# Text norms of a cosine attention as rows on all partitions, instead of columns that are spread later

**Profiler page.** The page is one execution under the profiler, slowest core; times in us unless marked ns, Lnnn a source line. Parts: engine busy times, 40 slices in busy tenths (PEclk is TensorE's granted clock), DMA queues, the critical chain, the costliest instruction groups (busy, mean ns, idle before and its releaser), DMA issues.

```text
span 548.9 us, 13032 instructions
## 1 busy us (share of the span) xinstructions
PE 525.2 (96%) x4164; PEld 341.2 (62%) x4164; DVE 399.9 (73%) x892; ACT 307.0 (56%) x592; POOL 249.1 (45%) x242
## 2 busy tenths in 40 slices
PE   5988999999899999999899999999999999999994
PEld 3667778465565656566566667666666656556562
DVE  0387898867888776666888888888888845587765
ACT  3546777752246655454677777777777743233221
POOL 3001313145068777764534434434443006777771
PEclk9999999999999999999999999999999999999999
DMA  8997776568014210102233333333434212655452
GB/s 202 324 383 262 236 248 204 182 203 276 2 48 165 59 40 0 40 4 77 78 98 117 108 100 106 112 103 99 116 106 107 61 59 78 183 161 156 147 161 77
DMA packets 53436, 72.55 MB, mean 132 GB/s; under 512 B 8048, under 2 KB 43440, under 8 KB 53376
## 3 DMA queue, kind: packets, MB, share of 16 engines
q1 hardware_dynamic: 44048, 51.23, 28.9%
q0 software_dynamic: 8608, 17.91, 12.4%
q10 hardware_dynamic: 720, 2.62, 1.4%
HBM read 49.64 MB, written 22.09 MB: 131 GB/s over the span
## 4 chain that ended last, share of the span: by engine, by line
PE 76%; DVE 9%; DMA 6%; issue 3%; ACT 3%; SPq 1%; POOL 1%; DVEq 0%; POOLq 0%; ACTq 0%
PE bank L1478 23%; PE bank L1574 17%; PE bank L1499 11%; PE bank L1600 9%; PE bank L1584 4%; DMA ROWS<-yrow,posi 4%; PE bank L1558 3%; DMA X<-in_x 2%; PE bank L1373 2%; DVE st L847 2%; PE bank L1339 2%; DVE X L1101 1%; PE bank L1353 1%; PE bank L1361 1%; DVE G L1113 1%
## 5 line engine op out<-in xcount | busy, mean ns | idle before, releaser
L1478 PE MATMUL bank<-XTC,WS 128*128 128x512 f16 x768 | 176.3, 379 | 1.6 <-DVE WS L925 1.0
L566 POOL DMA_INDIRECT ROWS<-xrow,idx x72 | 78.6, 1091 | 102.1 <-PE bank L1558 89.0
L1478 PEld LDWEIGHTS bank<-XTC,WS 128*128 128x128 f16 x768 | 74.6, 98 | 80.4 <-DVE WS L925 1.3
L1574 PE MATMUL bank<-WR,XTB 128*64 x432 | 100.1, 381 | 0.6 <-DVE STAGE L1221 0.5
L1574 PE MATMUL bank<-STAGE,XTB 128*64 128x512 f16 x432 | 100.1, 381 | 0.0
L793 ACT ACTIVATE STAGE<-WR 128x1024 f16 x72 | 76.8, 1066 | 17.9 <-PE bank L1600 17.6
L549 POOL DMA_INDIRECT slot_token<-tokid,sloti x64 | 70.6, 1103 | 34.9 <-issue 19.2
L583 POOL DMA_INDIRECT ROWS<-yrow,posi x64 | 64.4, 1007 | 47.5 <-DMA yrow<-ROWS 28.3
L715 ACT ACTIVATE SIL<-bank 128x512 f32<-128x512 f32 x63 | 37.6, 596 | 70.5 <-PE bank L1478 69.3
L1574 PEld LDWEIGHTS bank<-WR,XTB 128*64 128x64 f16 x432 | 44.6, 110 | 43.5 <-issue 7.1
L1499 PE MATMUL bank<-WS,GS 128*128 128x256 f16 x516 | 63.4, 273 | 2.9 <-DVE GS L1279 1.6
(11 more groups left out here) (171 smaller groups left out, 837.4 us busy)
## 6 DMA issues: line engine op xcount, KB each, us to landing
WR<-in_routed_w SPq DMA_DIRECT2D x39, 256.0 KB, 4.5
yrow<-ROWS SPq DMA_DIRECT2D x72, 128.0 KB, 1.7
X<-in_x SPq DMA_DIRECT2D x4, 1024.0 KB, 13.7
xrow<-STAGE SPq DMA_DIRECT2D x8, 512.0 KB, 4.7
xtd<-STAGE SPq DMA_DIRECT2D x8, 512.0 KB, 3.0
out<-X SPq DMA_DIRECT2D x7, 512.0 KB, 3.4
WR<-in_shared_w SPq DMA_DIRECT2D x3, 1024.0 KB, 14.0
XTC<-xtd ACTq DMA_DIRECT2D x5, 512.0 KB, 3.4
```

The source lines that it names most:

```text
L566: pool.indirect_dma_start(out=XG[:, u, :], out_offset=None, in_=xrow, in_offset=bass.IndirectOffsetOnAxis(ap=idx[:, b:b + 1].bitcast(U32), ...
L1478: last = pe.matmul(acc[:, :], WS[:, wx, at:at + P], XTC[:, u, xx, k, :], start=(k == 0 and m == 0), stop=(k == KD - 1 and m == 2))
L1574: last = pe.matmul(bank[u][part, :], XTB[:, b % 4, xx, k, part], w[s], start=(k == 0 and m == 0), stop=(k == KD - 1 and m == 2), tile_posi ...
```

**Timings so far.**

| | before |
|---|---|
| median of three runs | 550.33 us (548.78 to 552.43) |
| the profiled execution, its own time | 550.6 us |
| its span | 548.9 us |
| PE busy | 525.2 us (96%) |
| DVE busy | 399.9 us (73%) |
| ACT busy | 307.0 us (56%) |
| granted TensorE clock | full throughout |

**Reference program.**

```python
# x: 16 x 256 tokens of 256; ctx_768: 16 x 256 text tokens of 192
def _L0_xattn_ref(visual_features, text_features, Wv, bv, Wt, bt):
    v = jnp.einsum('bsd,hd->bsh', visual_features, Wv) + bv     # H = 128
    t = jnp.einsum('bsd,hd->bsh', text_features, Wt) + bt
    dots = jnp.einsum('bih,bjh->bij', v, t)
    vn = jnp.linalg.norm(v, axis=-1)
    tn = jnp.linalg.norm(t, axis=-1)
    denom = jnp.maximum(vn[:, :, None] * tn[:, None, :], EPS)
    return dots / denom
...
x = x + tanh(g_xattn) * _L0_xattn_ref(_layernorm(x), ctx_768, Wv, bv, Wt, bt)
x = x + tanh(g_ffn) * _L0_ffn_ref(_layernorm(x), ...)
# _L0_ffn_ref: a shared SwiGLU of width 1024, plus 16 experts of width 256, two for each token
```

**Modification.** The sum over the squared text is taken with a 128x128 matrix of ones as the stationary operand, so that all 128 partitions get the row of 512 sums. ScalarE takes its root into a new row tile `TNR` (128x4096, over the first half of the text's input, which is no longer needed by then), VectorE inverts it in place, chunk by chunk, and ScalarE scales the tile M from `TNR` directly. The products of `row_norms` are gone. The text's input is now held free of expert weights only in its first half, so the number of expert slots loaded during the rounds (`EARLY`) falls from 5 to 2; the rest are loaded after them.

```diff
-        CTX_FROM = -(-arena_at[0] // SLOT)
         CTX = arena([2, TOK])
+        TNR = CTX[:, 0, :]
+        CTX_FROM = -(-(E * SLOT - 2 * TOK) // SLOT)
...
+            def text_root(c):
+                act.wait_ge(t_norm, c + 1)
+                act.activation(TNR[:, c * CW:(c + 1) * CW], bank[(2, 7)[c % 2]][:, :], ACT.Sqrt).then_inc(t_root, 1)
...
             def scales(c, first=False):
                 act.wait_ge(rv_ready, c + 1)
-                act.wait_ge(rb, c + 1)
+                act.wait_ge(rt_ready, c + 1)
...
-                        last = act.activation(M[:, 2 * u + i, :], bank[6][:, u * D:(u + 1) * D], ACT.Copy,
+                        last = act.activation(M[:, 2 * u + i, :], TNR[:, ds(c * CW + u * D, D)], ACT.Copy,
                                               scale=rv[:, 2 * u + i:2 * u + i + 1])
...
-            for c in range(1, 6):
+            act.wait_ge(c_ready, 1)
+            text(1)
+            for c in range(2, 6):
                 text(c)
-            act.wait_ge(c_ready, 1)
+                text_root(c - 2)
             deviation1(0)
             text(6)
+            text_root(4)
             act.wait_ge(sdrow_zero, 1)
             deviation_rows(0)
             text(7)
+            text_root(5)
             lead_v(0, True)
-            act.wait_ge(t_norm, NC)
-            act.activation(tn[:, :], bank[2][:, 0:NT], ACT.Sqrt).then_inc(t_sqrt, 1)
+            text_root(6)
             lead_norm(0, True)
+            text_root(7)
...
+            def inverse_text(c):
+                part = TNR[:, c * CW:(c + 1) * CW]
+                dve.wait_ge(t_root, c + 1)
+                dve.tensor_scalar(part, part, TINY, None, ALU.max).then_inc(t_max, 1)
+                dve.wait_ge(t_max, c + 1)
+                dve.reciprocal(part, part).then_inc(rt_ready, 1)
...
+            inverse_text(0)
+            inverse_text(1)
             statistics(0)
             variances(0)
...
+            inverse_text(2)
             inverse_deviations(0)
-            for g in range(1, 4):
-                statistics(g)
+            statistics(1)
+            inverse_text(3)
+            statistics(2)
+            statistics(3)
             variances(1)
-            dve.wait_ge(t_sqrt, 1)
-            link1(dve.tensor_scalar(tn[:, :], tn[:, :], TINY, None, ALU.max))
-            dve.reciprocal(rt[:, :], tn[:, :]).then_inc(rt_ready, 1)
...
             normalise2(0, True)
+            inverse_text(4)
             dve.wait_ge(clip1_ready, 2)
             attend(1)
...
             normalise2(1)
+            inverse_text(5)
+            inverse_text(6)
+            inverse_text(7)
             with dve.Fori(2, LAST) as c:
...
             def t_norms(c):
                 u = c % 2
                 pe.wait_ge(t_sq, c + 1)
-                for k in range(TPC):
-                    last = pe.matmul(bank[2][:, c * TPC + k:c * TPC + k + 1], SQT[:, u, k * P:(k + 1) * P],
-                                     ones[:, 0:1], start=True, stop=True)
-                last.then_inc(t_norm, 1)
+                if c >= 2:
+                    pe.wait_ge(t_root, c - 1)
+                pe.matmul(bank[(2, 7)[u]][:, :], ones[:, :], SQT[:, u, :], start=True, stop=True).then_inc(t_norm, 1)
...
-            def row_norms(c, first=False):
-                if first:
-                    pe.wait_ge(rt_ready, 1)
-                else:
-                    pe.wait_ge(m_ready, c * 2)
-                for i in range(TPC):
-                    last = pe.matmul(bank[6][:, i * P:(i + 1) * P], rt[:, ds(c * TPC + i, 1)].to_broadcast([P, P]),
-                                     ident[:, :], start=True, stop=True)
-                last.then_inc(rb, 1)
```

More of the change, by code:

```diff
@@ L111, in flamingo_block @@
         clip1 = sb("clip1", [P, NT], F32)
-        tn = sb("tn", [P, NT], F32)
-        rt = sb("rt", [P, NT], F32)
         vn = sb("vn", [P, TPC], F32)
@@ L248, in flamingo_block @@
         t_norm = sem("t_norm")
-        t_sqrt = sem("t_sqrt")
+        t_root = sem("t_root")
+        t_max = sem("t_max")
         rt_ready = sem("rt_ready")
@@ L265, in flamingo_block @@
         v_sq = sem("v_sq")
-        rb = sem("rb")
         n_mm = sem("n_mm")
@@ L1345, in values @@
                 last.then_inc(v_mm, 1)
-            def row_norms(c, first=False):
-                if first:
-                    pe.wait_ge(rt_ready, 1)
-                else:
-                    pe.wait_ge(m_ready, c * 2)
-                for i in range(TPC):
-                    last = pe.matmul(bank[6][:, i * P:(i + 1) * P], rt[:, ds(c * TPC + i, 1)].to_broadcast([P, P]),
-                                     ident[:, :], start=True, stop=True)
-                last.then_inc(rb, 1)
             def v_norms(c, first=False):
                 pe.wait_ge(v_sqr, c + 1)
-                pe.wait_ge(t_sqrt, 1) if first else pe.wait_ge(vn_sq, c)
+                pe.wait_ge(t_root, NC - 1) if first else pe.wait_ge(vn_sq, c)
                 for k in range(TPC):
@@ L1403, in router_rows @@
                 pe.wait_ge(lt_out, c + 1)
+                pe.wait_ge(t_root, NC)
                 pe.matmul(bank[7][:, ds(c * (TPC * E), TPC * E)], LTS[:, :],
@@ L1422, in _ @@
             v_norms(0, True)
-            row_norms(0, True)
             values(1)
             v_norms(1)
-            row_norms(1)
             dots(1)
@@ L1433, in _ @@
             v_norms(2)
-            row_norms(2)
             for c in range(2, LAST):
@@ L1443, in _ @@
                 v_norms(c + 1)
-                row_norms(c + 1)
             dots(LAST, logits=LAST - 2)
@@ L1524, in _ @@
             hidden(0, 0, 0, first=True, load=16)
-            pe.wait_ge(m_ready, 2 * NC)
             router(LAST - 1, bank[6][:, 0:P])
```

**Estimate beforehand.** TensorE and VectorE were taken as nearly full, with VectorE's own 8.22 us period setting the rounds. Added VectorE work, 7.1 + 3.75 + 11.2 - 0.8 = 21.3 us, gave 571.5 us, range 565 to 577.

**Outcome.** The kernel now needs 4.5% more time.

| | before | after |
|---|---|---|
| median of 8 runs | 550.8 us (548.78 to 552.61) | 575.48 us (574.43 to 576.98) |
| ratio to before | | 1.0447, 95% interval 1.0425 to 1.0469 |
| span of the profiled execution | 548.9 us | 574.5 us |
| PE busy | 525.2 us | 532.2 us |
| DVE busy | 399.9 us | 428.4 us |

What follows compares the result with a forecast made beforehand.

Steps and rivals of the forecast that it cites:

- The price of the reciprocal: VectorE's inversion of each 512-element chunk: about 6.1 ns an element, 3.25 us, or 3.75 us with the maximum ahead.
- The rival: Reciprocal near 1.3 ns an element and rounds 1 us shorter each: 549 us; within 1% 0.03, faster by over 1% 0.01.
- the removed products: TensorE's spreading products, 1.0 to 1.14 us a round; removing them gains nothing, as VectorE repeats every 8.22 us by itself.
- The late expert loads: Three expert loads move behind the rounds; the prediction gave them nothing.
- the first one: Head and early rounds: after four chunks in the head, the second round starts 7.1 us later before its own chunk.
- 5 and 7.5 us of new work in the head: Four chunks on VectorE in the head: two cost the statistics about 5 us, two more 7.5 us.
- fifth chunk ahead of the second multiplication: The second round's own chunk on VectorE adds 3.75 us.
- second to third multiplication, three chunks: Three chunks in a row on VectorE before the loop add 11.2 us.
- slack in the first loop round: Slack of 0.8 us in the first loop round is used up, taking 0.8 us off the delay.
- behind the experts: After the rounds, shared products keep TensorE full, so the delay stays to the end.

**Why the prediction was right, and where its sum was not.**

The prediction said slower, 571.5 us within 565 to 577; 575.48 us was measured. The main cause is the reciprocal on VectorE. Eight reciprocals of 128x512 took 26.8 us where one of 128x32 had taken 0.35 us; with a multiplication in their place and all else of the change kept, the kernel took 552.70 us instead of 575.82 us.

- **The price of the reciprocal was right.** Three small ones in the trace of before (203, 296 and 352 ns for 8, 24 and 32 elements) gave 3.25 us for 512; it took 3.35 us. The rival, that a wide reciprocal runs near 1.3 ns an element like other VectorE work, is refuted: 6.25 ns. (The rival's 549 us also takes 1 us off five rounds only; off all eight its terms make 546.) The Trainium skill, VectorE: DVE Perf Modes, section "First, the fixed hardware budget", says that the reciprocal is an iterative division, repeated on the first slices of the pipe. The trace shows only its price, which fits: a multiplication of the same size took 0.43 us, an eighth.

- **That the removed products were worth nothing in the loop was right.** These are the products that spread the norms into rows. Before and after, VectorE repeats every 8.22 us, and with seven of the eight groups left out of the kernel before it still did. TensorE was busy almost without a gap there and the chain of waits ran over it, but its work was not what set the period. The seven groups, 7 us of TensorE, gave back 2.6 us (0.8 to 4.4), of which the trace shows 0.9 us in the first rounds.

- **The late expert loads cost nothing measurable**, as predicted: with only their order changed the kernel before took 557.55 us beside 557.62, a ratio of 0.9994 (0.9956 to 1.0033).

- **The term that was mis-sized is the first one**, that the second round would start 7.1 us later before its own chunk. It started 12.0 us later (its normalising at 58.29 instead of 46.29 us), 4.9 us more. Two steps of the prediction failed there.
  - About 1.9 us is its own addition. It named 5 and 7.5 us of new work in the head and 1.15 us less of one wait, 11.35 us, and VectorE's first multiplication was indeed 10.9 us late. From there only "part of" a wait of 2.38 us was to be won back, and even the whole of it leaves 9.0 us, not 7.1. (VectorE's first chunk began at 19.49 us, not near 18; a wait of 1.15 us and the old inversion of 0.5 us, which the prediction did not subtract, made up for it.)
  - About 3.0 us is TensorE's clock, for which the prediction had no term. TensorE had stood for 7.23 us and came back at half clock, so VectorE's wait of 2.38 us did not shrink but grew to 3.51 us. With idle products in TensorE's waits, which kept the clock up there, that wait was 0.65 us and the normalising started at 55.25 us, 9.0 us later than before. The prediction counted TensorE's idle time as free, and it wasn't.

- **The clock took more, behind these rounds, where the prediction put nothing.** In the second loop round VectorE waited 1.87 us instead of 0.53, because the dots took 3.73 us; the first twelve shared products took 4.45 us instead of 2.76. By these rows the clock cost 3.0 + 1.3 + 1.7 = 6.0 us in all. Keeping TensorE busy in the waits with products that nobody reads took the changed kernel from 575.82 to 571.41 us, so 4.4 us of it are shown by a run.

The sum by the two first traces, in us at the points where the delay can be read:

| step | predicted | measured |
|---|---|---|
| start of the second round's normalising | 7.1 | 12.0 |
| fifth chunk ahead of the second multiplication | 3.75 | 3.7 |
| second to third multiplication, three chunks | 11.2 | 10.9 |
| slack in the first loop round | -0.8 | -0.9 |
| wait in the second loop round | 0 | 1.3 |
| first shared products at half clock | 0 | 1.7 |
| behind the experts | 0 | -3.1 |
| sum | 21.3 | 25.6 |

The last term was not expected either, and most of it is not shown to be the change's. At the last expert block the delay was still 28.7 us, and what follows took 96.0 us instead of 99.1. But 99.1 us is the first profile of before alone: the kernel before took 96.9 us there with the spreading products left out and 97.3 us with only the loads moved, and the other profiles of the changed kernel and its variants 95.6 to 96.5 us. The first profile of before alone had a wait of 2.1 us of TensorE for a split of the hidden tile. What caused that wait stays open. Up to the last expert block the rows add up to 28.7 us, which on top of 550.3 us would be 579 us, above the stated range. That the time fell inside it is in part luck.

The difference between the kernels depends on the run: 4.5% in the first comparison, 3.4% in the later one, in which the changed kernel stood at 575.82 us and the kernel before had gone from 550.8 to 557.44 us. The likely reason is when x lands: at 20.7 us in the first profile of before, and at 23.5 us with half clock behind it in a later one of nearly the same kernel, while the changed one has reciprocals to do until 26.9 us. No profile of before itself from the later runs shows it.

**What to carry to other kernels.**

Price an operation at its new shape by the slope between small ones in the trace, and count the elements of one partition: values that were spread one to a partition and are then held by all 128 partitions give VectorE 128 times as many elements (4096 instead of 32 here, 26.8 us instead of 0.35). Before a product is taken off a busy TensorE, look whether another engine repeats in the same period with a wait that is only the round trip of its own result; if so, the product costs nothing there. And idle time is not free on TensorE: behind stands of 4.1 to 7.2 us the same dots took 3.7 us instead of 1.95, and the engine that waited for them waited longer.

**What the runs showed of the hardware.**

The VectorE reciprocal took 6.25 ns an element against 427 ns for a whole multiplication of 512 elements, and it ran at 3.35 us whether or not GpSimd worked beside it (in the changed kernel the one of 74.23 to 77.50 us lay over a GpSimd instruction from 75.07 to 77.20 us).

Other VectorE instructions did become slower beside it. In the changed kernel with multiplications in place of the reciprocals, these two met (VectorE, then GpSimd):

```profile
59.24 2.61 DVE L905 TENSOR_TENSOR X<-X,WR 128x512 f32 x2
...
58.57 2.13 POOL L523 TENSOR_TENSOR STAGE<-STAGE 128x1024 f16<-128x1024 f32 x1 [5.40 <-ACT STAGE L655]
```

The two additions (VectorE's) take 1.28 us elsewhere. One maximum of the changed kernel with 16 idle products in TensorE's waits took 1.84 us instead of 0.36. It started at 70.80 us and lay likewise under a GpSimd instruction from 70.23 to 72.36 us. The Trainium skill, GPSIMD Engine Reference, section "1. Specifications", says that GpSimd shares its SBUF interfaces with VectorE and contends with VectorE instructions in a two-port mode or with two inputs in SBUF. The additions, with two inputs, fit it; that the maximum, with one, ran in a two-port mode is not to be seen in the trace. So a change that only moves VectorE's work in time can gain or lose 1.3 to 1.5 us by what it meets.

TensorE's clock did not fall behind every wait of one length. Behind the same wait of 2.36 us in the head of the changed kernel the text product took 1.88 us in the first profile (full clock), 3.00 in a second one, and 2.73 and 3.62 in the two with idle products further on. So the cost of a short stand varies from run to run.
